# The router and the experts in one block with self-attention, the first half of the routing inside its last steps

### Which function is being tuned?

```python
x = x + xattn(layernorm(x), ctx)      # 16 heads of 32
x = x + attn(layernorm(x))            # 16 query heads, 4 key heads of 128, rotary
n = layernorm(x)                      # 2048 tokens x 512, the routing starts here
r = n * rsqrt(mean(n * n) + 1e-6) * router_scale / sqrt(512)
logits = r @ router_logits            # 2048 x 8
choices = the two largest of each row
w = softmax(logits) / (sum of the two chosen)
for each expert e: rows = n[tokens that chose e]
    out = (gelu(rows @ gate[e]) * (rows @ up[e])) @ down[e] * expert_scale[e]
x = x + sum over the two choices of w * out
```

### Which lines change?

All of it is in one block. The routing of token groups 0 and 1 is interleaved with self-attention's steps `LAST - 2` and `LAST - 1`, on TensorE, ScalarE and VectorE; the first expert's gate and up weights are split there too. The routing of groups 2 and 3 stays behind self-attention, interleaved with the first three tiles of expert 0, which are written out before the loop over the tiles. The first two tiles are gathered from the first 1024 tokens and the third from the first 1536; the rank at which a later group starts in expert 0 is raised to 256 and 384 for that (`at_least_so_many`), which leaves slots unused if there are fewer. Half of the one-hots of groups 0 and 1, and a quarter of those of groups 2 and 3, are made by GpSimd, and all of them tile by tile. The buffers of the experts lie over those of the attentions, so that the loads of the second expert wait for the stores of x. The diff, cut to its core:

```diff
...
+        sp.wait_ge(wo_split_lo, KVH)
+        load_first_expert()
+        store_x(0)
+        load_first_down()
+        store_normed(0)
+        store_x(1)
+        load_ahead()
+        store_normed(1)
+        store_x(2)
+        store_normed(2)
+        store_weights(0)
+        store_x(3)
+        rest()
...
+        def routed_steps(turn_tokens, router, turn_logits, rank_tokens, invert):
+            i, kvh = LAST - 2, KVH - 1
+            project(i + 1, kvh, 2, (0, 1))
+            values(i)
+            project(i + 1, kvh, 2, (2, 3, 4))
+            turn_tokens(0, (0, 1))
+            project(i + 1, kvh, 2, [5])
+            turn_tokens(0, (2, 3))
+            project_out(i, kvh, [0])
+            pe.wait_ge(mem["turned_out"], 3)
+            turn_values(i + 1)
+            pe.wait_ge(mem["turned_out"], 4)
+            scores(i + 1)
+            project_out(i, kvh, [1])
+            pe.wait_ge(v_out, i + 2)
+            router(0)
+            project_out(i, kvh, [2])
+            pe.wait_ge(s_turned, i + 2)
+            turn_logits(0)
+            project_out(i, kvh, [3])
+            rank_tokens(0)
+
+            i = LAST - 1
+            project(i + 1, kvh, 3, (0, 1))
+            values(i)
+            project(i + 1, kvh, 3, (2, 3, 4))
+            turn_tokens(1, (0, 1))
+            project(i + 1, kvh, 3, [5])
+            turn_tokens(1, (2, 3))
+            project_out(i, kvh, [0])
+            pe.wait_ge(o_lo, BPT * (i + 2))
+            invert(0)
+            pe.wait_ge(mem["turned_out"], 7)
+            turn_values(i + 1)
+            pe.wait_ge(mem["turned_out"], 8)
+            scores(i + 1)
+            project_out(i, kvh, [1])
+            pe.wait_ge(v_out, i + 2)
+            router(1)
+            project_out(i, kvh, [2])
+            pe.wait_ge(s_turned, i + 2)
+            turn_logits(1)
+            pe.wait_ge(mem["slots_read"], 1)
+            values(i + 1)
+            project_out(i, kvh, [3])
+            rank_tokens(1)
...
+            turn_tokens, router, turn_logits, rank_tokens, invert, rest = following["tensor"](pe)
+            step(LAST - NG + 1, KVH - 1, 0)
+            routed_steps(turn_tokens, router, turn_logits, rank_tokens, invert)
             project_out(LAST, KVH - 1, range(GT), last=True)
+            rest()
...
+        def routed_step(i, g, round_gate_up, tokens_out, logits_out):
+            copy_vt(i + 1)
+            act.wait_ge(qk_full, 5 * (i + 1))
+            round_gate_up(0, 0, range(2 * g, 2 * g + 1))
+            outputs_high(i, ot_hi)
+            round_gate_up(0, 0, range(2 * g + 1, 2 * g + 2))
+            tokens_out(g)
+            copy_v(i + 1)
+            exponent(i + 1)
+            logits_out(g)
...
+        def routed_projections(i, g, gate_up_low):
+            outputs_low(i, ot_hi, ot_lo)
+            copy_qk(i + 1, [1])
+            gate_up_low(0, 0, range(2 * g, 2 * g + 1))
+            copy_qk(i + 1, [2])
+            normalise3(g, (0, 1))
+            copy_qk(i + 1, [3])
+            normalise3(g, (2, 3))
+            gate_up_low(0, 0, range(2 * g + 1, 2 * g + 2))
+            copy_qk(i + 1, [4])
+            residual(i, g + 1, [0])
...
+            i = LAST - 2
+            copy_qk(i + 1, [0])
+            routed_projections(i, 0, gate_up_low)
+            shift(i + 1)
+            residual(i, 1, [1])
+            normalise(i + 1)
+            residual(i, 1, [2])
+            pick(0)
+            residual(i, 1, [3])
+
+            i = LAST - 1
+            locate(0)
+            dve.wait_ge(proj_out, 9 * i + 5)
+            moments3(1)
+            copy_qk(i + 1, [0])
+            one_hots(0)
+            routed_projections(i, 1, gate_up_low)
+            mean_squares(early)
+            rows_of_slots(0, None)
+            shift(i + 1)
+            residual(i, 2, [1])
+            normalise(i + 1)
+            residual(i, 2, [2])
+            pick(1)
+            outputs_low(LAST, last_hi, last_lo)
+            residual(i, 2, [3])
+
+            dve.wait_ge(proj_out, 9 * LAST + 5)
+            moments3(2)
             residual(LAST, NG - 1, [0])
-            dve.wait_ge(proj_out, 9 * LAST + 5)
-            moments3(NG - 2)
+            locate(1)
             residual(LAST, NG - 1, [1])
-            normalise3(NG - 3)
+            normalise3(2)
             residual(LAST, NG - 1, [2])
-            normalise3(NG - 2)
+            at_least_so_many(1, HEAD[0] * P)
+            one_hots(1)
+            below_top(early, 1)
             residual(LAST, NG - 1, [3])
+            for t in range(GT):
+                dve.wait_ge(proj_out, 9 * LAST + 6 + t)
+                last_stats(t)
+            rest()
...
-NSLOT = 46
+NSLOT = 48
+HEAD = (2, 3)
...
+    VECTOR_HOTS = [[(0, range(SOME))]] * 2 + [[(0, range(SOME)), (1, range(SOME // 2))]] * 2
+    POOL_HOTS = [[(1, range(SOME))]] * 2 + [[(1, range(SOME // 2, SOME))]] * 2
...
+    def one_hots(eng, g, part, made):
+
+        if g == 1:
+            eng.wait_ge(inverted, 1)
+        for j, tiles in part:
+            for t in tiles:
+                at = g * SOME + t
+                eng.tensor_scalar(row_hot(g, j)[:, t, :], iota_p, row[:, j, at:at + 1], None, ALU.is_equal).then_inc(made, 1)
+                eng.tensor_scalar(slot_hot(g, j)[:, t, :], iota_c, col[:, j, at:at + 1], token[:, at:at + 1],
+                                  ALU.is_equal, ALU.mult).then_inc(made, 1)
+
...
             store(XOUT - 1)
-            load_gate_up(1, 0, range(CH_GU // 2))
-            sp.wait_ge(logit_t_full, NG - 1)
-            load_down(0)
-            store_weights(EARLY, 1)
-            store_weights(LATE, 2)
-            load_gate_up(1, 0, range(CH_GU // 2, CH_GU))
-            with sp.Fori(0, E - 2) as e:
-                load_gate_up(e + 2, chunks_before(e))
-                load_down(e + 1, chunks_before(e) + CH_GU)
-            load_down(E - 1, chunks_before(E - 2) + CH_GU)
+            store_weights(1)
+            store_weights(2)
+            load_gate_up(1, range(CH_DN))
+            load_down(1)
+            load_gate_up(2)
+            with sp.Fori(2, E - 1) as e:
+                load_down(e)
+                load_gate_up(e + 1)
+            load_down(E - 1)
...
             turn_tokens(2)
+            pe.wait_ge(*mem["attention_over"])
+            invert(1)
             router(2)
             turn_logits(2)
             turn_tokens(3)
             rank_tokens(2)
             router(3)
+            pe.wait_ge(turned_out, NT)
+            turn_inputs(0)
             turn_logits(3)
+            pe.wait_ge(gu_lo, CH_GU)
+            project_gate(0, 0)
             rank_tokens(3)
+            project_up(0)
+            turn_inputs(1)
             invert(2)
+            project_gate(1, 0)
+            turn_activations(1)
+            project_up(0)
             invert(3)
+            turn_inputs(2)
+            pe.wait_ge(dn_lo, CH_DN)
+            project_down(1, 0)
+            following(2, 0, 0)
             count = over_tiles(pe, first, following)
...
+        def at_least_so_many(g, n):
+
+            chain(dve.tensor_scalar(earlier[:, (g + 1) * SOME, 0:1], earlier[:, (g + 1) * SOME, 0:1], float(n), None, ALU.max))
...
+            dve.tensor_scalar(var[:, FIRST:NT], mv[:, FIRST:NT, 1], LN_EPS, None, ALU.add).then_inc(var_done, 1)
+            combine(EARLY, 1)
+            rows_of_slots(1, slice(0, HEAD[0]))
+            dve.wait_ge(rstd_done, 1)
+            for t in range(FIRST, NT):
+                dve.tensor_scalar(xn_last[:, t - FIRST, :], x_sb[:, t, :], mv[:, t, 0:1], rstd[:, t:t + 1],
+                                  ALU.subtract, ALU.mult).then_inc(normed, 1)
+            mean_squares(MID)
+            mean_squares(LATE)
+            pick(2)
+            locate(2)
+            at_least_so_many(2, HEAD[1] * P)
+            hots(2, slice(0, 1))
+            below_top(MID, 2)
             inputs_low(0)
             capture(0)
             move_weight(0)
+            hots(2, slice(1, 2))
+            pick(3)
+            combine(MID, 2)
+            below_top(LATE, 3)
+            cubic(0)
+            times_gate(0)
+            locate(3)
+            inputs_low(1)
+            capture(1)
+            rows_of_slots(2, slice(*HEAD))
+            gelu(0)
+            activate(0, 0)
+            move_weight(1)
+            hots(3)
+            combine(LATE, 3)
+            down_low(0, 0)
+            activations_low(1)
+            cubic(1)
+            times_gate(1)
+            rows_of_slots(3, slice(HEAD[1], E * COLS))
+            gelu(1)
+            inputs_low(2)
+            capture(2)
+            activate(1, 0)
+            move_weight(2)
+            tables()
+            following(2, 0, 0)
+            gate_up_low(1, 1, range(CH_GU))
...
...
-            second = {}
+            second, third = {}, {}
...
-            second.update(self_attention(nc, mem, head, out, load_routing))
+            second.update(self_attention(nc, mem, head, out, load_routing, third))
```

(215 more changed lines are left out.)

933 lines of the change are left out of this document (409 added, 524 removed).

### What did one profiled run look like?

How to read it: one execution, slowest core, us unless ns; L and a number is a source line. 1 busy time by engine, 2 the same in 40 slices (tenths; PEclk the granted TensorE clock), 3 DMA queues, 4 the chain that set the end, 5 groups by cost and what they waited for, 6 DMA issues and landing times. The chain is left out here.

```text
span 1104.1 us, 24757 instructions
## 1 busy us (share of the span) xinstructions
PE 1035.2 (94%) x9672; PEld 841.6 (76%) x9673; DVE 641.4 (58%) x1199; ACT 310.8 (28%) x522; POOL 133.6 (12%) x172
## 2 busy tenths in 40 slices
PE   5879999899999999999999998865999999999996
PEld 5768887688888888878888887534888788788884
DVE  4567887664544546444554555686564665664652
ACT  4233334221121112111122101232353544443432
POOL 0000010000000000000000000201233333333332
PEclk9899999999999999999999999996999999999999
DMA  7000030001100110001100110563454654663333
GB/s 262 11 5 9 5 101 2 3 1 58 39 2 2 58 39 1 1 2 58 39 1 1 39 39 1 185 229 97 125 140 90 165 130 106 164 169 64 90 59 46
DMA packets 45138, 72.72 MB, mean 66 GB/s; under 512 B 6416, under 2 KB 14736, under 8 KB 45072
## 3 DMA queue, kind: packets, MB, share of 16 engines
q1 hardware_dynamic: 28560, 43.53, 11.8%
q0 software_dynamic: 7920, 18.76, 9.2%
q10 hardware_dynamic: 8592, 9.44, 2.7%
HBM read 53.56 MB, written 18.16 MB: 65 GB/s over the span
## 5 line engine op out<-in xcount | busy, mean ns | idle before, releaser
L741 PE MATMUL proj<-xt_hi,sa_wq_hi 128*128 128x512 f32 x256 | 101.7, 397 | 0.0
L742 PE MATMUL proj<-xt_lo,sa_wq_hi 128*128 128x512 f32 x256 | 99.8, 390 | 0.1
L743 PE MATMUL proj<-xt_hi,sa_wq_lo 128*128 128x512 f32 x256 | 99.7, 389 | 0.0
L741 PE MATMUL proj<-sa_wo_hi,sa_ot_hi 128*128 128x512 f32 x240 | 97.4, 406 | 0.0
L742 PE MATMUL proj<-sa_wo_lo,sa_ot_hi 128*128 128x512 f32 x240 | 94.1, 392 | 0.0
L743 PE MATMUL proj<-sa_wo_hi,sa_ot_lo 128*128 128x512 f32 x240 | 94.0, 392 | 0.0
L919 DVE TENSOR_TENSOR sa_qt<-proj,consts 128x512 f32<-128x512 f32 x64 | 44.0, 688 | 84.4 <-PE proj L743 84.4
L927 DVE TENSOR_TENSOR x<-proj,x 128x512 f32<-128x512 f32 x64 | 43.6, 682 | 67.0 <-PE proj L743 67.0
L1750 DVE TENSOR_TENSOR moe_at_lo<-moe_turn,moe_at_hi 128x512 fp32r<-128x512 f32 x35 | 24.1, 688 | 79.6 <-ACT moe_at_hi L1497 79.6
L1391 PE MATMUL moe_gate<-moe_ew,moe_xgt_hi 128*128 128x512 f32 x140 | 57.3, 409 | 4.0 <-DVE moe_half_gelu L1724 2.2
L737 POOL TENSOR_TENSOR rstd<-var,rsqrt_power 128x4 f32<-128x4 f32 x3 | 3.3, 1116 | 472.5 <-DVE var L968 472.5
(11 more groups left out here) (251 smaller groups left out, 2383.9 us busy)
## 6 DMA issues: line engine op xcount, KB each, us to landing
moe_gu_raw<-experts_dram SPq DMA_DIRECT2D x32, 512.0 KB, 4.6
moe_dn_raw<-experts_dram SPq DMA_DIRECT2D x16, 512.0 KB, 6.0
out_dram<-x SPq DMA_DIRECT2D x4, 1024.0 KB, 4.3
x<-x_dram SPq DMA_DIRECT2D x1, 3072.0 KB, 14.0
raw<-aq_dram ACTq DMA_DIRECT2D x3, 1024.0 KB, 5.0
raw<-ao_dram ACTq DMA_DIRECT2D x3, 1024.0 KB, 5.2
xn_dram<-x SPq DMA_DIRECT2D x3, 1024.0 KB, 12.5
raw<-xq_dram ACTq DMA_DIRECT2D x4, 256.0 KB, 5.7
```

What stands on the lines that cost most here:

```text
L741: pe.matmul(out, lhs_hi, rhs_hi, start=first, stop=False)
L742: pe.matmul(out, lhs_hi, rhs_lo, start=False, stop=False)
L743: return pe.matmul(out, lhs_lo, rhs_hi, start=False, stop=last)
```

### How fast was the old version?

| | us |
|---|---|
| median of 3 runs | 1105.98 (1105.07 to 1106.86) |
| profiled execution | 1105.86 |
| its span | 1104.1 |
| TensorE matmuls busy | 1035.2 (94%) |
| VectorE busy | 641.4 (58%) |
| ScalarE busy | 310.8 (28%) |
| GpSimd busy | 133.6 (12%) |

### Faster or slower?

Run time went down by 0.78%.

| | before | after |
|---|---|---|
| median of 5 runs, us | 1105.98 (1105.07 to 1107.36) | 1097.7 (1096.41 to 1100.31) |
| ratio, 95% interval | | 0.9922 [0.9906, 0.9938] |
| span of the profiled execution | 1104.1 | 1094.8 |
| TensorE matmuls busy | 1035.2 | 1033.0 |
| VectorE busy | 641.4 | 646.1 |

What follows compares the result with a forecast made beforehand. TensorE was taken to bound self-attention, VectorE's chains the stretch behind it. 15 + 46 + 3 = 64 us against 75.6, and about 4 us more from filled waits, made 16 us saved: 1090 us, range 1077 to 1102.

Steps and rivals of the forecast that it cites:

- the stage that was forecast: First turning of tokens after self-attention to the end of the second tile's down product: 75.6 us before the change.
- the 16 forecast: Whole kernel: 64 us against 75.6, and about 4 us more from filled waits, so 16 us saved.
- TensorE is the bound in self-attention and not between the blocks: Self-attention: TensorE busy 20.0 of 20.0 us, VectorE 10.1; between the blocks, in 740 to 750 us, VectorE 9.1, TensorE 3.1.
- The stall of 10 us: Self-attention's two fuller steps: VectorE's new work stalls TensorE 10 us; with one more tile, 1109 us; slower had chance 0.10.
- The moved work costs 15 us in self-attention, stalls 3, and 4 are gained from a filled gap: Self-attention: moved routing some 15 us of TensorE, stalls 3 us; filled waits there and at the block's boundary save about 4.
- 46 us from self-attention's end to the end of the second tile's down product: Behind self-attention: 31 us of bare TensorE work, but VectorE's chains for groups 2 and 3 stretch it to 46 us.
- Raised ranks may cost one more tile: Expert 0 lacking tokens in the first 1024: one more tile of 36 matmuls and its turnings, 9 us; slower had chance 0.10.
- From there on all is as before: Behind the second tile's down product: unwritten assumption that the 16 us saved there remain saved at the kernel's end.

### Why the saving was half of the forecast: two losses behind the stage that was forecast

The main cause first. The change takes 24 us out of the kernel up to the third tile, more than the 16 forecast, and gives 15 back behind it, in two places that the forecast did not look at. The loop over the tiles loses 6.4 us on the kernel before, because the expert loads are issued in another order and go out in bursts: with gate and up weights put back ahead of the down weights, and nothing else, the kernel takes 1089.87 us against 1108.03 for the kernel before (ratio 0.9841, interval 0.9821 to 0.9861), where the change as it was has 0.9922 (0.9906 to 0.9938). The difference is 0.8%, some 9 us. The same swap made in the kernel before, alone, costs 8.3 us (ratio 1.0068, interval 1.0049 to 1.0087), so it is the order, and not the new places of the buffers. The loop that loads the weights has the two loads the other way round in the diff. The fourth and fifth tile lose the other 8.3 us, where three waits follow from the table of tiles that VectorE makes last: with these waits moved out of the way, and the table as late as it was, the stage from the third to the fifth tile takes 19.1 us instead of 26.8, and 18.5 in the kernel before. With loads and these three mended, the kernel takes 1081.91 us against 1106.77 (ratio 0.9778, interval 0.9753 to 0.9803): 24.9 us, about all that the change takes out up to the third tile.

Point by point:

- **TensorE is the bound in self-attention and not between the blocks.** Right. With the routing of two groups inside, TensorE is busy 19.99 of 20 us in 660 to 680, although VectorE went from 10.1 to 17.4 us there. The stall of 10 us that was named as the way to a slower kernel did not come.
- **The moved work costs 15 us in self-attention, stalls 3, and 4 are gained from a filled gap: 14 net.** Right in kind, and less: self-attention ends 9.7 us later. The gap of 3.2 us in 680 to 690, where TensorE waited for VectorE's softmax, is filled (10.0 of 10.0 us busy), and the stalls put at 3 us came to 0.4; the matmuls that moved took some 13 us, added up from the trace, where 15 was the estimate.
- **46 us from self-attention's end to the end of the second tile's down product, set by VectorE.** Close: 42.5 us (714.8 to 757.3, where the third tile's gate product starts), against 76 before. In 740 to 750 us VectorE is busy 8.8 us of 10. The down product that ends there is the first tile's, made in the second tile's turn; the point in time is the one that the sum uses.
- **Raised ranks may cost one more tile.** They did not: 35 tiles before and after. Expert 0 has five.
- **From there on all is as before.** This step was not written out, but the sum rests on it, since it took the saving at the second tile for the saving at the end; and it is the one that failed. The kernel was 24.1 us ahead at the third tile, 15.8 at the fifth and 9.3 at the end, so 8.3 us were saved where 16 were forecast. That the time lies inside the forecast's range is luck: the stage itself did better than its estimate by 8 us, and with the 16 us of the estimate and the same loss behind it the saving would have been about 1 us.

No run takes the 24 us up to the third tile apart: what the routing inside self-attention, the one-hots on GpSimd and the joined blocks gave of them is not shown.

The loss between the fifth tile and the end is TensorE's waiting for gathers, 6.8 us in five waits, one each in experts 1 to 5. In the kernel before there is none. SyncE keeps its order, so a load that must wait for the weights that are split last holds back the four behind it, whose buffers are free by then; six loads, 3 MB, leave within some 4 us, and a gather issued behind them landed after 6.6 us, where the same tile's took 4.1 before. With the loads spread no gather in that loop took over 4.4 us. The Trainium skill, DMA: Bandwidth & Descriptors, section Issuing engines are not separate DMA queues, says that transfers started by different engines run on the same 16 DMA engines and interleave. The trace agrees: the gather that GpSimd issued at 813.0 us, behind the last of SyncE's six loads (811.7), landed at 819.6, ahead of that load (820.4).

The loss at the fourth and fifth tile came apart in three steps. The table is done at 762.1 us, though the slots' rows are there at 756.0. The fourth tile's gather waits for it, lands at 768.4, and TensorE idles 5.0 us and then runs at its lower clock (1.2 GHz) for some us; with that gather ahead of the table the stage from the third to the fifth gate product went from 26.8 to 23.5 us (the kernel before: 18.5). GpSimd also frees the output buffer only behind the table, and ScalarE, which keeps its order, holds the activations for the next down product back behind a copy into that buffer; with the release ahead of the table that wait of 1.4 us went, but the fifth tile's gate product came only 0.4 us earlier. And the next copy waits for the first tile's scatter, which adds that tile's rows to x and needs the table as well, with 4.2 us of rounding the second expert's weights behind it, and VectorE's splits and a down product behind those; with the copy moved behind the rounding as well, the stage went to 19.1, and the time from 1087.07 to 1081.91 us on one chip. In the time the first step is 2.9 us with the loads in order, and the second is within the intervals. No run made the table itself earlier; that the second and the third wait come from it is read from the program's order and the traces.

### What carries over to other kernels?

Follow the saving, point by point of the work, to the end of both traces: a kernel that is 24 us ahead at one stage and 9 at the end has lost it somewhere that can be named. When loads are moved to another place in a queue that keeps its order, ask of each what it waits for, and put those whose buffers come free first in front; the bytes and the buffers may be the same and a burst still comes out. A gather that a product waits for is the first to pay for that burst. And where a wait that is taken away comes back under another name, look for the same late event behind the new one, before an engine that is 90% busy is blamed.

### What did the runs show of the hardware?

- A gather of 128 rows took 3.5 us in the median, 3.6 to 4.8 beside the spread loads of the kernel before, and 6.2 to 7.1 behind six loads of 512 KB issued within some 4 us, in the changed kernel and in the kernel before with its loads swapped.
- One-hots of 128x128, with two operations each, took GpSimd 893 ns and VectorE 361 ns in the mean; in the kernel before, where VectorE made them all, they took it 337.
- The granted clock was 0.58 in 765 to 770 us, behind TensorE's 5 us of waiting, and 0.73 in 770 to 775, when it was busy again all the time; with the wait gone it was 1.00 in both:

```profile
765.00:770.00 5.00, 1.58 (x6) 1.49 (x7) 2.40 (x4) 2.42 (x5) 3.04 (x4) 0.58 0.37 63
770.00:775.00 5.00, 5.00 (x17) 3.94 (x17) 1.59 (x4) 1.22 (x3) 1.10 (x1) 0.73 0.45 96
```

```profile
765.00:770.00 5.00, 4.91 (x22) 3.73 (x22) 2.68 (x6) 1.41 (x3) 2.61 (x3) 1.00 0.42 52
770.00:775.00 5.00, 4.24 (x23) 3.30 (x21) 3.60 (x4) 5.00 (x7) 2.88 (x3) 1.00 0.35 95
```
